# LoRA-A products of two-adapter groups in the spare output channels of the short FFN block

### What does this kernel compute?

```python
def lora_add(base, inp, A, B):
    Ab = A[layer_idx][lora_indices]
    Bb = B[layer_idx][lora_indices]
    t = jnp.einsum('bri,bni->bnr', Ab, inp)
    return base + jnp.einsum('bor,bnr->bno', Bb, t) * SCALE      # SCALE = 0.5
gate = lora_add(jnp.einsum('bnh,fh->bnf', x, W_gate), x, A_gate, B_gate)
up = lora_add(jnp.einsum('bnh,fh->bnf', x, W_up), x, A_up, B_up)
act = jax.nn.silu(gate) * up
down = lora_add(jnp.einsum('bnf,hf->bnh', act, W_down), act, A_down, B_down)
```

### Which lines change?

The short block (96 channels) becomes the first one of a group. Its weight tables get 32 more columns, and before each group the two adapters' rows of A, for gate and for up, are written there, so that the 24 matmuls of the block also make LoRA-A of a pair group, in partitions 96 to 127 of the block's output. `lora_a` goes; groups of more adapters keep its matmuls, at the end of block 0. LoRA-B of blocks 0 and 1 is taken out of the blocks and put later. The contraction of LoRA-B in a pair group has 96 rows instead of 128, and ScalarE and VectorE make one table less for a block. The outputs' sums (`keep_sums`, `keep_lp`) move behind the next group's block 0, and the pieces of `post` move: the transposes after block 2 (before: 0), the mixing matmuls after block 6 (before: 5). Also changed are the order of the channels in the weight layouts on the host, and the two instructions instead of one for each chunk of the gate and up weights at the start.

```diff
-FW = [min(P, F - P * f) for f in range(FB)]
+FW = [F - P * (FB - 1)] + [P] * (FB - 1)
+FO = [sum(FW[:f]) for f in range(FB + 1)]
+FX = FB * P
+TAIL = 2 * R
+assert FW[0] + TAIL == P
...
+PE_POST, ACT_POST, DVE_POST = {2: 0, 3: 1, 5: 4, 6: 5}, {2: 0, 4: 3, 5: 4}, {4: 2, 5: 4, 7: 6}
...
+    c[:, K_HI] = i // TAIL != 1
...
+        def tails(tables, agu):
+
+            rows = agu[:, :, :].rearrange("p b (c q r) -> p q c b r", c=KC, q=2)
+            return [(t[:, :, FW[0]:P].rearrange("p c (s r) -> p c s r", s=2), rows[:, q, :, 4:6, :]) for q, t in enumerate(tables)]
...
+            def base(g, f, first):
+
+                n, cols = g * FB + f, slice(f * P, (f + 1) * P)
+                wait(pe, mul_done, n - 1)
+                if f == 0:
+                    if first:
+                        pe.wait_ge(stage_hi, ST_W)
+                        pe.wait_ge(stage_lo, ST_W)
+                    pe.wait_ge(xt_hi_ready, 2 * (g + 1))
+                    pe.wait_ge(xt_lo_ready, 2 * (g + 1))
+                    pe.wait_ge(tail_hi_ready, g + 1)
+                    pe.wait_ge(tail_lo_ready, g + 1)
+                dst = gu_bank[(g + f) % 2]
+                terms = [(w, c, k, m, q) for q, w in enumerate(((wg_hi, wg_lo), (wu_hi, wu_lo))) for c in range(KC)
+                         for k, m in ((0, 0), (0, 1), (1, 0))]
+
+                def term(at):
+                    w, c, k, m, q = terms[at]
+                    return pe.matmul(dst[:, q * GT:(q + 1) * GT], w[k][:, c, cols], (xt_hi, xt_lo)[m][:, c, :],
+                                     start=(at == 0), stop=False, skip_group_check=True)
+
+                for at in range(len(terms) - 1):
+                    term(at)
+                if f > 0:
+                    term(-1)
+                    return
+
+                def last_and_lora_a(pair):
+                    last = term(-1)
+                    if not pair:
+                        for q in range(2):
+                            for c in range(KC):
+                                lhs = [x[:, c * 2 + q, :, :].rearrange("p b r -> p (b r)") for x in (agu_hi, agu_lo)]
+                                last = three(m_bank[0][:, q * GT:(q + 1) * GT], lhs, (xt_hi[:, c, :], xt_lo[:, c, :]), c == 0, c == KC - 1)
+                    last.then_inc(lora_a_done, 1)
+
+                by_kind(g, last_and_lora_a)
+
+            def lora_b(g, f):
+                dst, k = gu_bank[(g + f) % 2], (g + f) % 2
                 pe.wait_ge(b_hi_ready, g * FB + f + 1)
-                pe.wait_ge(b_lo_ready, g * FB + f + 1)
+                pe.wait_ge(b_x_ready, g * FB + f + 1)
                 if f == 0:
                     pe.wait_ge(t_hi_ready, g + 1)
-                    pe.wait_ge(t_mix_ready, g + 1)
+                    pe.wait_ge(t_rows_ready, g + 1)
                     pe.wait_ge(t_lo_ready, g + 1)
 
-                def lora_b(pair):
-                    k = f % 2
-                    terms = ((b_mix[k], t_mix),) if pair else ((b_hi[k], t_hi), (b_hi[k], t_lo), (b_lo[k], t_hi))
+                def add(pair):
+                    terms = ((b_x[k], t_x),) if pair else ((b_hi[k], t_hi), (b_hi[k], t_x), (b_x[k], t_hi))
+                    rows = 3 * TAIL if pair else P
                     for q in range(2):
                         for n, (b, t) in enumerate(terms):
-                            last = pe.matmul(parts[q], b[:, q, 0:w], t[:, q, :], start=False,
+                            last = pe.matmul(dst[0:FW[f], q * GT:(q + 1) * GT], b[0:rows, q, 0:FW[f]], t[0:rows, q, :], start=False,
                                              stop=(q == 1 and n == len(terms) - 1), skip_group_check=True)
                     last.then_inc(gu_done, 1)
 
-                by_kind(g, lora_b)
+                by_kind(g, add)
...
-            lora_a(0)
+            base(0, 0, True)
+            base(0, 1, True)
+            lora_b(0, 0)
+            lora_b(0, 1)
 
 
             for g in range(NG):
                 first, last = g == 0, g == NG - 1
-                for f in range(FB):
-                    gate_up(g, f, first)
-                    if not first:
-                        post(g - 1, f)
-                    if f >= 2:
-                        if f == FB - 1 and not last:
-                            transpose_x1(g + 1, (g + 1) % 2, (g + 1) // 2)
-                        down(g, f - 2, first)
+                for f in range(2, FB):
+                    base(g, f, first)
+                    lora_b(g, f)
+                    if not first and f in PE_POST:
+                        post(g - 1, PE_POST[f])
+                    if f == FB - 1 and not last:
+                        transpose_x1(g + 1, (g + 1) % 2, (g + 1) // 2)
+                    down(g, f - 2, first)
                 down(g, FB - 2, first, [0])
                 if not last:
-                    lora_a(g + 1)
+                    base(g + 1, 0, False)
                 down(g, FB - 2, first, [1])
+                if not last:
+                    base(g + 1, 1, False)
+                    lora_b(g + 1, 0)
                 down(g, FB - 1, first)
+                if not last:
+                    lora_b(g + 1, 1)
...
+            act_pair = act.alloc_register("act_pair")
+
             def split_agu(g):
+                act.reg_load(act_pair, is_pair[0:1, bass.ds(g, 1)])
+                with act.If_eq(act_pair, 0):
+                    act.wait_ge(agu_loaded, 16 * GB * (g + 1))
+                    wait(act, lora_a_done, g)
+                    copy(agu_hi[:, :, :, :], agu[:, :, :].rearrange("p b (q r) -> p q b r", r=R))
                 act.wait_ge(agu_loaded, 16 * GB * (g + 1))
                 wait(act, lora_a_done, g)
-                copy(agu_hi[:, :, :, :], agu[:, :, :].rearrange("p b (q r) -> p q b r", r=R)).then_inc(agu_hi_ready, 1)
-
-            agu_pair_reg = act.alloc_register("act_pair")
-
-            def mix_agu(g):
-
-                act.reg_load(agu_pair_reg, is_pair[0:1, bass.ds(g, 1)])
-                with act.If_ne(agu_pair_reg, 0):
-                    act.wait_ge(agu_lo_ready, g + 1)
-                    copy(agu_hi[:, :, 4:6, :], agu_lo[:, :, 4:6, :].bitcast(F32)).then_inc(agu_mixed, 1)
+                for dst, rows in tails((wg_hi, wu_hi), agu):
+                    last = copy(dst, rows)
+                last.then_inc(tail_hi_ready, 1)
+
+            def split_t(g):
+                act.reg_load(act_pair, is_pair[0:1, bass.ds(g, 1)])
+                with act.If_ne(act_pair, 0):
+                    act.wait_ge(t_f_ready, g + 1)
+                    copy(t_hi[FW[0]:P, :, :], t_f[FW[0]:P, :, :]).then_inc(t_hi_ready, 1)
+                    copy(t_x[0:TAIL, :, :], t_f[FW[0]:P, :, :])
+                    copy(t_x[TAIL:2 * TAIL, :, :], t_f[FW[0]:P, :, :]).then_inc(t_rows_ready, 1)
                 with act.Else():
-                    act.wait_ge(agu_lo_ready, g + 1)
-                    copy(agu_hi[:, :, 4:6, :], agu[:, 4:6, :].rearrange("p b (q r) -> p q b r", r=R)).then_inc(agu_mixed, 1)
-
-            def split_t(g):
-                act.wait_ge(t_f_ready, g + 1)
-                copy(t_hi[:, :, :], t_f[:, :, :]).then_inc(t_hi_ready, 1)
-                copy(t_mix[0:32, :, :], t_f[0:32, :, :])
-                copy(t_mix[64:P, :, :], t_f[64:P, :, :]).then_inc(t_mix_ready, 1)
-
-            def split_b(g, f):
-                h = int(f >= FH[0])
+                    act.wait_ge(t_f_ready, g + 1)
+                    copy(t_hi[:, 0, :], t_f[:, 0, :]).then_inc(t_rows_ready, 1)
+                    copy(t_hi[:, 1, :], t_f[:, 1, :]).then_inc(t_hi_ready, 1)
+
+            def split_b(g, par, f):
+                h, k = int(f >= FH[0]), (par + f) % 2
                 if f in (0, FH[0]):
                     act.wait_ge(bst_loaded[h], 16 * GB * (g + 1))
                 wait(act, gu_done, g * FB + f - 1)
-                c0 = (f - h * FH[0]) * P
-                copy(b_mix[f % 2][0:96, :, 0:FW[f]], bst[h][0:96, :, c0:c0 + FW[f]])
-                copy(b_hi[f % 2][:, :, 0:FW[f]], bst[h][:, :, c0:c0 + FW[f]]).then_inc(b_hi_ready, 1)
+                c0 = FO[f] - FO[h * FH[0]]
+                copy(b_hi[k][:, :, 0:FW[f]], bst[h][:, :, c0:c0 + FW[f]]).then_inc(b_hi_ready, 1)
...
+            def keep_lp(g):
+                act.wait_ge(down_done, g * FB + FB)
+                for u in range(2):
+                    c0 = DR * (1 - u)
+                    copy(lp[:, u, :], bank[2 * u][:, c0:c0 + LP]).then_inc(lp_copied, 1)
...
-                    copy(act_hi[f % 3][0:FW[f], :], sg[f % 2][0:FW[f], :]).then_inc(act_hi_ready, 1)
+                    wait(act, down_done, i - 2 if f > 1 else i - 1)
+                    copy(act_hi[f % 3][0:FW[f], :], sg[k][0:FW[f], :]).then_inc(act_hi_ready, 1)
                     if first:
                         split_stage(ST_W + f, w2_hi[0:FW[f], f, DR:DR + W2C])
-                    if not first:
-                        post(g - 1, f)
+                    elif f == 0:
+                        keep_lp(g - 1)
```

(207 more changed lines are left out.)

19 lines of the change are left out of this document (9 added, 10 removed).

### What does the profiler show before the change?

How to read it: one execution, slowest core, us unless ns; L and a number is a source line. 1 busy time by engine, 2 the same in 40 slices (tenths; PEclk the granted TensorE clock), 3 DMA queues, 4 the chain that set the end, 5 groups by cost and what they waited for, 6 DMA issues and landing times.

```text
span 1186.9 us, 26727 instructions
## 1 busy us (share of the span) xinstructions
PE 1135.3 (96%) x8252; PEld 1078.7 (91%) x8253; DVE 626.1 (53%) x1678; ACT 494.7 (42%) x1381; POOL 28.9 (2%) x21
## 2 busy tenths in 40 slices
PE   5899799879999999999999999999999999999997
PEld 5688677679999999999999999999999999999996
DVE  5455454455546454646464645454645555554542
ACT  3133112244444444545353535353544454444442
POOL 1000340000000000000000000000000000000000
PEclk9899999979999999999999999999999999999998
DMA  7331486543223231323222222223231313132310
GB/s 272 128 116 63 146 271 211 180 124 109 70 60 90 52 91 50 89 53 85 73 66 73 65 74 65 77 61 86 56 94 48 91 50 97 48 96 53 89 31 19
DMA packets 100170, 108.96 MB, mean 92 GB/s; under 512 B 18320, under 2 KB 71312, under 8 KB 99130
## 3 DMA queue, kind: packets, MB, share of 16 engines
q1 hardware_dynamic: 91946, 88.60, 27.1%
q10 hardware_dynamic: 6928, 12.76, 2.9%
q0 software_dynamic: 1152, 5.64, 1.6%
HBM read 86.04 MB, written 20.88 MB: 90 GB/s over the span
## 4 chain that ended last, share of the span: by engine, by line
PE 88%; SPq 4%; DVE 3%; DMA 2%; issue 2%; ACT 1%; DVEq 0%; ACTq 0%
PE bank L732 41%; PE bank L775 23%; PE bank L567 4%; PE bank L568 4%; PE bank L569 4%; PE bank L746 3%; PE bank L805 2%; DMA xs<-in_x 1%; PE bank L714 1%; PE bank L713 1%; PE bank L688 1%; SPq L378 1%; DMA wd<-in_w_down 1%; DVE xl L1074 1%; PE bank L794 1%
## 5 line engine op out<-in xcount | busy, mean ns | idle before, releaser
L1031 ACT ACTIVATE sg<-bank 128x256 f32<-128x256 f32 (+1 forms) x176 | 67.4, 383 | 371.4 <-PE bank L746 371.2
L1423 DVE TENSOR_TENSOR sg<-sg,bank 128x256 f32<-128x256 f32 (+1 forms) x176 | 73.9, 420 | 274.9 <-ACT sg L1031 274.8
L732 PE MATMUL bank<-xt_hi,wg_hi 128*128 128x256 f32 (+1 forms) x704 | 201.2, 286 | 0.0
L732 PE MATMUL bank<-xt_lo,wu_hi 128*128 128x256 f32 (+1 forms) x704 | 199.2, 283 | 0.0
L732 PE MATMUL bank<-xt_lo,wg_hi 128*128 128x256 f32 (+1 forms) x704 | 199.0, 283 | 0.0
L732 PE MATMUL bank<-xt_hi,wg_lo 128*128 128x256 f32 (+1 forms) x704 | 198.3, 282 | 0.0
L732 PE MATMUL bank<-xt_hi,wu_hi 128*128 128x256 f32 (+1 forms) x704 | 198.1, 281 | 0.0
L732 PE MATMUL bank<-xt_hi,wu_lo 128*128 128x256 f32 (+1 forms) x704 | 197.8, 281 | 0.0
L775 PE MATMUL bank<-w_hi,act_hi 128*128 128x274 f32 (+1 forms) x704 | 161.5, 311 | 0.4 <-ACT act_hi L837 0.4
L775 PE MATMUL bank<-w_lo,act_hi 128*128 128x274 f32 (+1 forms) x704 | 152.7, 298 | 0.0
L775 PE MATMUL bank<-w_hi,act_lo 128*128 128x274 f32 (+1 forms) x704 | 152.1, 298 | 0.0
(11 more groups left out here) (209 smaller groups left out, 1862.6 us busy)
## 6 DMA issues: line engine op xcount, KB each, us to landing
bst<-in_b_gu SPq DMA_DIRECT2D x128, 96.0 KB, 3.0
ad<-in_a_down SPq DMA_DIRECT2D x128, 88.0 KB, 2.0
bst<-in_b_gu SPq DMA_DIRECT2D x128, 76.0 KB, 2.6
xs<-in_x SPq DMA_DIRECT2D x136, 64.0 KB, 2.4
x_sorted<-x1o ACTq DMA_DIRECT2D x34, 256.0 KB, 2.5
agu<-in_a_gu SPq DMA_DIRECT2D x128, 64.0 KB, 1.9
xo<-x_sorted SPq DMA_DIRECT2D x128, 64.0 KB, 1.8
out<-xo SPq DMA_DIRECT2D x124, 64.0 KB, 1.6
```

The costliest lines, as they stand in the source:

```text
L732: pe.matmul(part, weights[k][:, c, cols], (xt_hi, xt_lo)[m][:, c, :], start=(c == 0 and n == 0 and part is parts[0]), stop=False, skip_gro ...
L1031: act.activation(sg[f % 2][0:FW[f], :], gu_bank[f % 2][0:FW[f], 0:GT], ACT.Silu).then_inc(silu_done, 1)
L1423: dve.tensor_tensor(s, s, gu_bank[f % 2][0:FW[f], GT:2 * GT], ALU.mult).then_inc(mul_done, 1)
```

### What were the times without the change?

| what | value |
|---|---|
| time, median of 3 runs | 1192.8 us (1189.13 to 1194.73) |
| the profiled execution's own time | 1188.77 us |
| its span | 1186.9 us |
| TensorE matmul busy | 1135.3 us (96%), 8252 matmuls |
| VectorE busy | 626.1 us (53%) |
| ScalarE busy | 494.7 us (42%) |
| chain that ended last | TensorE 88% of the span; gate and up (L732) 41%, down (L775) 23% |
| LoRA-A matmuls (L713 and L714) | 128 and 128, so 16 groups of 16: all groups are pair groups |
| gate/up/LoRA-B tables (`bst`) | median 3.0 us from issue to landing for the first half, 2.6 us for the second |
| granted TensorE clock, mean | 0.98 |

### Faster or slower?

Slower: a run takes 0.83% more time than it did.

The kernel took 1200.7 us, median of 14 runs (1193.26 to 1209.87), beside 1190.71 us of the kernel before (14 runs, 1188.96 to 1195.76): 1.0083 times the time before, 95% interval 1.0064 to 1.0101. 16 LoRA-A matmuls a group are gone, and the time has gone up by 0.8%.

What follows compares the result with a forecast made beforehand. TensorE was taken to bound the kernel, its matmuls following without a gap in the 16 groups. 1192.8 - 30.4 (LoRA-A) - 1 (first group) + 4.5 (group boundary) = 1166 us, range 1158 to 1177 us.

Steps and rivals of the forecast that it cites:

- What the change saves: In the 16 groups, 16 LoRA-A matmuls of TensorE each go: 16 x 1.90 = 30.4 us saved.
- 1 us more at the start: First group, which runs at half clock and waits for the adapter tables: perhaps 1 us more saved.
- the 32 added channels: Block 0, widened from 96 to 128 output channels: no cost, as 24 matmuls of a 128-channel block take 2.85 us.
- What goes back at the boundary for VectorE's sums: Group boundary: sums (2.0 us) precede block 2's table, ready near 609.1, wanted about 608.9; 0.3 us a group, 4.5 us.
- When the LoRA-B tables land: Group boundary: the LoRA-B tables land near 599.9, just ahead of the end of block 0 at 600.3.
- With the mixing one block later they are issued until 596.9: SyncE's DMA queue: mixing 4.7 us later moves the end of the LoRA-B tables' issue from 592.23 to 596.9.
- The other side: Later loads make every group wait over 2.3 us for LoRA-B tables or input, 15 times: 1200 us; slower, chance 0.03.

### Why was the prediction wrong?

The prediction was 1166 us, with a range of 1158 to 1177 us, and the time was 1200.7 us beside 1190.7 us before: slower instead of faster.

**The main cause.** The change moved the mixing matmuls of a group from after block 5 to after block 6. The DMA queue of SyncE stores and loads behind them, one part after the other (B tables, outputs, input, LoRA-B tables, A_down tables), and so the LoRA-B and A_down tables of the next group came too late: ScalarE waited 43.9 us for the first and 19.6 us for the second, VectorE stood behind it, TensorE waited up to 2.2 us at the LoRA-B of blocks 0 and 2, and after five of these waits its clock was granted at half. With the mixing put back after block 5, and the small steps ahead of it one block earlier, the kernel took 1165.4 us, and with the LoRA-B tables alone issued ahead of the B tables it took 1165.7 us. In the kernel before, the move of the mixing by itself cost 10 us (1202.4 beside 1192.4 us).

**What the change saves: right in the main.** I took 1.90 us of LoRA-A off each group, 30.4 us, 1 us more at the start, and nothing for the 32 added channels: block 0 took 2.87 us, a block of 128 before 2.85. With the LoRA-B tables issued early the groups take 56.0 us instead of 57.4, 1.4 us less. The 1 us at the start can't be told: the first group ends at 303.0 us before, at 303.1 us after and at 304.2 us with the tables early, and two kernels with the same start differ by 2.3 us there. That the kernel with the loads in time lands so near to 1166 us is in part luck: its second group takes 56.3 us instead of 61.5, as a wait of 2.5 us for the B tables and the half clock behind it are gone there, and this was not in the sum.

**What goes back at the boundary for VectorE's sums, 0.3 us a group: near, but not for that reason.** With the LoRA-B tables issued early, 1.9 - 1.4 = 0.5 us a group went back, and there TensorE did not wait for the table of block 2 at all. In two groups of each kernel read by the starts of their rows, the matmuls of gate and up take 31.6 us a group instead of 31.5, the down matmuls 18.6 instead of 18.4, LoRA-B up to 0.1 us more, and the step behind the small transposes after block 2 takes 0.25 us more in every second group. Why these are longer was not tried.

**When the LoRA-B tables land: right, but taken as harmless, which it was not.** I had them land "just ahead of the end of block 0", 5.75 us after the transposes; they were used 5.8 us after them. ScalarE then had stood 2.39 us for them, but the rows of LoRA-A were still ready for the LoRA-B of block 0 in that group. In nine others TensorE waited there, 0.4 to 1.8 us. With these tables as late but the jump of the queue's loop taken out the kernel took 1172.0 us, 6.3 more than with the tables early: late LoRA-B tables by themselves were not free.

**The step that failed: I ended the queue there.** "With the mixing one block later they are issued until 596.9" was as far as I followed it, and I never asked for what the queue sends next. The A_down tables come behind, and in every second group a jump of 2.67 us between the two. They were issued 7.4 us after the transposes instead of 3.5, and ScalarE stood 3.17 us for them. In the program's order of ScalarE and VectorE the rounding of block 0, its low parts, the sums and the table for block 2 all come behind them. With the jump alone taken out the kernel took 1172.0 us.

**What was not in the sum at all: the clock.** 20.5 us at half clock lost 10.2 us of work. Of the 33.5 us by which the steps from the second to the last group are longer than with the LoRA-B tables early (819.3 against 785.8 us), 18 us are TensorE's visible waits and 10.2 the clock. Most of the rest stands beside these waits: from the LoRA-B of block 0 to the down matmuls behind it the step is 0.35 to 0.46 us longer in 11 groups, 4.2 us together.

**The other side had been named, and priced at nothing.** "Loads that come a block later make every group wait" with 1200 us was the way to slower in the prediction, with a chance of 0.03. It asked for 2.3 us in every group; in fact some groups lost nothing, several over 4 us and one 7, and it is luck that the sum is the same. The slack on which that chance hung was the thing to read: in the kernel before, the LoRA-B tables were issued only 1.9 us ahead of the transposes, and a block is 4.7 us.

### What carries over to other kernels?

When a change moves a step that a DMA queue waits for, follow that queue to its last transfer before the next such step, with loop jumps in it, and compare each landing with its first use; a queue in which each part follows the one before it hands every delay on. A saving on the bounding engine is only as good as the slack of what feeds it, and a wait costs more than its length when the clock falls behind it, as it did behind five of the six waits of 1.6 to 2.2 us here. The Trainium skill, page "Perfetto Trace Analysis", section "Optimization Strategy", says to find for each gap the semaphore behind it and to make that dependency start sooner. Here that was one load moved up, and it turned 1200.7 us into 1165.7 us.

### What did the runs show of the hardware?

- The jump back of a loop on SyncE's queue stood 2.67 us without an issue (3.95 us from the last LoRA-B table to the first A_down table with it, 1.0 us with the loop written out). One 8 KB transfer of the queue that brings in instructions lay inside it, and with the loop written out the run has 36 such transfers instead of 47.
- TensorE had six waits of 1.64 to 2.2 us in otherwise full groups. Behind five of them the granted clock was at half, four times for 3.4 us and once for 6.8; behind one of 1.73 us it was not. After waits of up to 1.2 us in this and the other kernels' later groups it never was.
- 24 matmuls with 96 output channels and 24 with 128 took the same time, 2.83 to 2.87 us.
